# A ViT block kernel: the attention stage with early takes one iteration sooner, and changes to the last expert pass and the output stage

### What is the reference?

```python
h = _L0_tok_ref(x, freq_bands, W)                       # sines and cosines, then one large product
h = concatenate([cls_tok, h], axis=1)                   # 513 tokens
# attention on _layernorm(h), 8 heads of 64 for q and k, 24 for v
h1 = _rmsnorm(x, norm1_w)
q = (h1 @ wq).reshape(b, l, H, DK)
k = (h1 @ wk).reshape(b, l, H, DK)
v = (h1 @ wv).reshape(b, l, H, DV)
qw = einsum('bihd,hdn->bihn', q, w_pos)
qr = einsum('bihn,ijn->bhij', qw, basis)                # relative position, basis depends on j - i
uk = einsum('hd,bjhd->bhj', u_param, k)[:, :, None, :]
vw = einsum('hd,hdn->hn', v_param, w_pos)
vr = einsum('hn,ijn->hij', vw, basis)[None]
scores = einsum('bihd,bjhd->bhij', q, k) * scale + (qr + uk + vr) * scale
attn = softmax(scores, axis=-1)
out = einsum('bhij,bjhd->bihd', attn, v).reshape(b, l, H * DV) @ wo + bo
...
# last stage on _layernorm(h): a second attention, then the experts, 2 of 8 for each image
a = _attn(x, ...)
x = _layernorm_global(a + x, ln1_w, ln1_b)              # mean and variance over all numbers of all images
hmid = _gelu(einsum('bnd,edf->benf', x, fc_w) + fc_b[None, :, None, :])
outs = einsum('benf,efd->bend', hmid, proj_w) + proj_b[None, :, None, :]
m = sum(vals[:, :, None, None] * take_along_axis(outs, idx[:, :, None, None], axis=1), axis=1)
x = _layernorm_global(m + x, ln2_w, ln2_b)
return h + x
```

### What was edited?

Attention: the position copies of tiles 5, 7 and 9 move from ScalarE to VectorE. The product of q for the last two heads goes to PSUM pair 2 in place of pair 0, VectorE adds the bias of tile 0 before it takes the last product, and repeats of k come one product later, the last one after the first tiles of scores. Takes of the next image's first products start one tile sooner on ScalarE, with their two halves in different tiles; the last early take stands ahead of the last put. Experts: the last pass's `down` goes through one half of the tokens and then the other, with adds and statistics for each half. Output: the transposes of the second block read all 128 partitions, and their 64 additional columns are written over afterwards or not read; stores alternate between the SyncE and the ScalarE queue.

```diff
@@ -477,6 +477,7 @@
 
     NG = H1 * NT
     AHEAD = 10
+    SHARED = 4
     LAG = 4
     LATE = 3
     RT, MR, TT = 4, 5, LATE + 1
@@ -488,14 +489,14 @@
     last_in_pair = [max([e for e in range(g) if score_pair(e) == score_pair(g)], default=None) for g in range(NG)]
     slot = lambda h: h if h < SLOTS else h - SLOTS
 
-    by_vector = lambda g: g >= AHEAD and g % 2 == 1
-    vector_parts = lambda n: max(0, (n - AHEAD) // 2)
+    by_vector = lambda g: g > SHARED and g % 2 == 1
+    vector_parts = lambda n: max(0, (n - SHARED) // 2)
     scalar_parts = lambda n: n - vector_parts(n)
     RING = s.RING
     sem = lambda n: s.sem(f"a_{n}")
-    (table_set, image_in, made, hi_done, prod_free, copied_k, part1, rest1, part2, part3, stacked) = (
+    (table_set, image_in, made, hi_done, prod_free, repeated_h, repeated_l, part1, rest1, part2, part3, stacked) = (
         sem("table_set"), sem("image_in"), sem("made"), sem("hi_done"),
-        sem("prod_free"), sem("copied_k"), sem("part1"), sem("rest1"), sem("part2"), sem("part3"),
+        sem("prod_free"), sem("repeated_h"), sem("repeated_l"), sem("part1"), sem("rest1"), sem("part2"), sem("part3"),
         [sem(f"stacked{i}") for i in range(2)])
     (pos_done, pos_out_a, pos_out_d, scores_done, biased, exp_done, flipped, put_a, put_d) = (
         sem("pos_done"), sem("pos_out_a"), sem("pos_out_d"), sem("scores_done"), sem("biased"), sem("exp_done"),
@@ -514,7 +515,7 @@
     EARLY_TILES = {NG - 10: 0, NG - 7: 1, NG - 4: 2}
     LAST_EARLY = EARLY - 1
     early_pair = lambda n, first: (3, 1, 0, 2)[n] if first else 2
-    late_pair = lambda n: (3, 1, 0, 3, 1, 0, 1, 0, 3)[n - EARLY]
+    late_pair = lambda n: (3, 1, 0, 3, 1, 0, 1, 2, 3)[n - EARLY]
     last_late = lambda n, pair: max([m for m in range(EARLY, n) if late_pair(m) == pair], default=None)
 
     after_product = lambda n, w: [g for g in [2 * (n - EARLY) + w - 2] if 0 <= g < AHEAD]
@@ -663,6 +664,8 @@
                         pe.wait_ge(prod_free, b * NP + EARLY)
                     else:
                         wait_position_out(g)
+                    if g == AHEAD:
+                        pe.wait_ge(prod_free, b * NP + last_late(NP, 2) + 1)
                     if g == 0:
                         pe.wait_ge(table_set, 1)
                     if h % G4 == 0 and t == 0:
@@ -678,7 +681,8 @@
                     if g < 2:
                         pe.wait_ge(prod_free, b * NP + last_late(NP, score_pair(g)) + 1)
                     if t == 0:
-                        pe.wait_ge(copied_k, b * 2 * H1 + 2 * h + 2)
+                        pe.wait_ge(repeated_h, b * H1 + h + 1)
+                        pe.wait_ge(repeated_l, b * H1 + h + 1)
                     if last_in_pair[g] is not None:
                         pe.wait_ge(biased, b * NG + last_in_pair[g] + 1)
                     if g == SUMMING[-1] + 2:
@@ -729,6 +733,8 @@
                     if n == EARLY:
                         pe.wait_ge(prod_free, EARLY)
                         pe.wait_ge(image_in, b + 1)
+                    elif late_pair(n) == 2:
+                        wait_position_out(AHEAD)
                     elif last_late(n, late_pair(n)) is None:
                         pe.wait_ge(image_done, b * 2 + 2)
                     else:
@@ -788,7 +794,7 @@
         @block.scalar
         def _(act):
 
-            def take(i, n, pair):
+            def take(i, n, pair, heads=(0, 1)):
 
                 kind, p = PRODS[n]
                 whole = psum2(pair)
@@ -799,10 +805,8 @@
                     if not isinstance(i, int):
                         act.wait_ge(stacked[p], 16 * 3 * G4 * i)
                     act.copy(halves(parts[:, p, 0, :]), whole).then_inc(hi_done, 1)
-                    act.wait_ge(rest1, i * 2 + p + 1)
-                    act.copy(parts[:, p, 1, :], rest[:, :]).then_inc(part2, 1)
                     return
-                for e in range(2):
+                for e in heads:
                     dst = (q if kind == "q" else kh)[0:DK1, 2 * p + e, 0:PADL]
                     act.copy(halves(dst), whole[DK1 * e:DK1 * e + DK1]).then_inc(hi_done, 1)
 
@@ -813,7 +817,11 @@
                     for e in range(2):
                         h = 2 * p + e
                         act.wait_ge(hi_done, i * NHI + first_parts(n) + e + 1)
-                        act.copy(kh[DK1:128, h, 0:PADL], kh[0:DK1, h, 0:PADL].bitcast(F32)).then_inc(copied_k, 1)
+                        act.copy(kh[DK1:128, h, 0:PADL], kh[0:DK1, h, 0:PADL].bitcast(F32)).then_inc(repeated_h, 1)
+
+            def second_part(i, p):
+                act.wait_ge(rest1, i * 2 + p + 1)
+                act.copy(parts[:, p, 1, :], rest[:, :]).then_inc(part2, 1)
 
             def image(b, more):
                 def position_out(g):
@@ -847,27 +855,35 @@
                         position_out(g)
                     take(b, n, late_pair(n))
                     for g in after_product(n, 1):
-                        position_out(g)
-                    repeat(b, n)
+                        if not by_vector(g):
+                            position_out(g)
+                    if n > EARLY:
+                        repeat(b, n - 1)
                 for g in range(NG):
                     if g >= LATE:
                         put(g - LATE)
                     if g + AHEAD < NG and not by_vector(g + AHEAD):
                         position_out(g + AHEAD)
+                    early = EARLY_TILES.get(g - 2) if more else None
+                    if early == 2:
+                        take(b + 1, early, 2, heads=(1,))
                     weigh(g)
+                    if g == 0:
+                        repeat(b, NP - 1)
                     if g == SUMMING[-1]:
                         values_copy(0, 0)
                         values_copy(0, 1)
-                    if more and g - 2 in EARLY_TILES:
-                        take(b + 1, EARLY_TILES[g - 2], 2)
-                        repeat(b + 1, EARLY_TILES[g - 2])
+                    if early in (0, 1):
+                        second_part(b + 1, early)
+                    if more and g - 1 in EARLY_TILES:
+                        take(b + 1, EARLY_TILES[g - 1], 2, heads=(0,))
                 put(NG - 3)
                 put(NG - 2)
-                values_copy(1, 0)
-                put(NG - 1)
                 if more:
                     take(b + 1, LAST_EARLY, 2)
                     repeat(b + 1, LAST_EARLY)
+                values_copy(1, 0)
+                put(NG - 1)
                 values_copy(1, 1)
                 act.wait_ge(values_out, b * 4 + 3)
                 act.copy(s.on_cls[:, :, bass.ds(b, 1)], on[:, :, 0:1]).then_inc(cls_kept, 1)
@@ -875,6 +891,8 @@
             act.wait_ge(pad_set, 5)
             for n in range(EARLY):
                 take(0, n, early_pair(n, True))
+                if PRODS[n][0] == "p":
+                    second_part(0, PRODS[n][1])
                 repeat(0, n)
             with act.Fori(0, B - 1) as b:
                 image(b, True)
@@ -925,9 +943,15 @@
                         return
                     dve.wait_ge(s.lo_done, i * H1 + 2 * p + 2)
                     dve.sem_inc(prod_free, 1)
+
+            def repeat(i, n):
+
+                kind, p = PRODS[n]
+                if kind == "k":
+                    dve.wait_ge(s.lo_done, i * H1 + 2 * p + 2)
                     for e in range(2):
                         h = 2 * p + e
-                        dve.tensor_copy(kl[DK1:128, h, 0:PADL], kl[0:DK1, h, 0:PADL].bitcast(F32)).then_inc(copied_k, 1)
+                        dve.tensor_copy(kl[DK1:128, h, 0:PADL], kl[0:DK1, h, 0:PADL].bitcast(F32)).then_inc(repeated_l, 1)
 
             def image(b, more):
                 def position_out(g):
@@ -964,9 +988,19 @@
                     dve.reciprocal(inv[rows, g % TT:g % TT + 1], total[rows, g % TT:g % TT + 1]).then_inc(total_inv, 1)
 
                 for n in range(EARLY, NP):
+                    for g in after_product(n, 1):
+                        if by_vector(g):
+                            position_out(g)
+                    if n == NP - 1:
+                        add_bias(0)
                     take(b, n, late_pair(n))
+                    if n < NP - 1:
+                        repeat(b, n)
                 for g in range(NG):
-                    add_bias(g)
+                    if g:
+                        add_bias(g)
+                    if g == 2:
+                        repeat(b, NP - 1)
                     if g >= LATE:
                         put(g - LATE)
                     if g + AHEAD < NG and by_vector(g + AHEAD):
@@ -978,10 +1012,12 @@
                     if more and g == 29:
                         load_image(b + 1)
                 invert(NG - 1)
-                for g in range(NG - LATE, NG):
-                    put(g)
+                put(NG - 3)
+                put(NG - 2)
                 if more:
                     take(b + 1, LAST_EARLY, 2)
```

(63 more changed lines are left out.)

### What does the profiler show before the change?

One profiled execution on the slowest core, in us unless ns is written; L12 is line 12 of the kernel. 1 busy time (PEld: TensorE's weight loads), 2 busy tenths in 40 slices (PEclk: granted clock), 3 DMA queues, 4 the chain that ended last, 5 costly groups with the idle time before them and its releaser, 6 DMA issues. The chain is left out here.

```text
span 1028.6 us, 20033 instructions
## 1 busy us (share of the span) xinstructions
PE 911.2 (89%) x6459; PEld 798.0 (78%) x6459; DVE 721.2 (70%) x1690; ACT 653.4 (64%) x1223; POOL 141.9 (14%) x204
## 2 busy tenths in 40 slices
PE   5999999999987898889887988799699995799995
PEld 5899999999975777567666766677498874799993
DVE  7899979979833885478637864697566245688764
ACT  5766757848625886588748864797553332686661
POOL 1000000000000244114411431054300000000000
PEclk9999999999988999999999999999799997799995
DMA  8003100089703684269416951596300120533101
GB/s 264 22 21 96 37 31 25 31 129 154 119 17 109 191 278 128 66 188 295 136 52 184 290 157 35 166 299 186 104 1 1 32 77 16 163 108 108 55 1 62
DMA packets 83798, 114.06 MB, mean 111 GB/s; under 512 B 12271, under 2 KB 44476, under 8 KB 83724
## 3 DMA queue, kind: packets, MB, share of 16 engines
q1 hardware_dynamic: 83724, 113.18, 39.8%
HBM read 62.31 MB, written 47.67 MB: 107 GB/s over the span
## 5 line engine op out<-in xcount | busy, mean ns | idle before, releaser
L400 PE MATMUL psum<-w,feat 128*128 128x192 f32 x960 | 168.2, 330 | 13.7 <-ACT feat L330 10.2
L400 PEld LDWEIGHTS psum<-w,feat 128*128 128x128 f32 x960 | 156.9, 192 | 14.6 <-issue 10.1
L615 POOL TENSOR_SCALAR a_scores<-a_scores,a_inv 112x514 f32<-112x514 f32 (+1 forms) x160 | 112.9, 707 | 290.8 <-DVE a_inv L964 290.3
L949 DVE CUSTOM_DVE_ANT_0 a_scores<-psum,a_bias 112x514 f32<-112x514 f32 (+1 forms) x160 | 109.8, 688 | 49.2 <-PE psum L688 42.1
L837 ACT ACTIVATE a_scores<-a_scores,a_least 112x514 f32<-112x514 f32 (+1 forms) x160 | 116.6, 729 | 13.7 <-DVE a_least L949 13.1
L418 PE MATMUL psum<-w_parts,parts 128*128 128x384 f32 x368 | 113.5, 373 | 3.3 <-DVE parts L232 2.8
L701 PE MATMUL psum<-ident,a_scores 112*112 112x112 f32 (+1 forms) x800 | 102.3, 260 | 14.1 <-DVE a_probsT L959 8.2
L330 ACT ACTIVATE feat<-turn 128x1024 f32<-128x1024 f32 (+1 forms) x60 | 58.4, 974 | 85.7 <-DVE turn L215 53.9
L688 PE MATMUL psum<-a_kh,a_q 128*112 128x258 f32 (+1 forms) x320 | 101.2, 337 | 7.1 <-DVE a_q L919 4.2
L701 PEld LDWEIGHTS psum<-ident,a_scores 112*112 112x112 f32 (+1 forms) x800 | 77.5, 136 | 35.6 <-POOL a_scores L615 18.4
L642 PE MATMUL psum<-h1T,place 96*128 (+3 forms) x320 | 86.9, 410 | 13.3 <-DVEq L912 6.9
(11 more groups left out here) (285 smaller groups left out, 1822.6 us busy)
## 6 DMA issues: line engine op xcount, KB each, us to landing
shear<-a_pos SPq DMA_DIRECT2D x128, 224.9 KB, 3.7
a_bias<-shear SPq DMA_DIRECT2D x128, 224.4 KB, 3.8
shear<-zero SPq DMA_DIRECT2D x20, 448.9 KB, 16.4
e_fc<-in_e_fc_dram SPq DMA_DIRECT2D x16, 384.0 KB, 3.9
x<-in_xT_dram SPq DMA_DIRECT2D x20, 256.0 KB, 3.0
e_proj<-in_e_proj_dram SPq DMA_DIRECT2D x8, 576.0 KB, 5.3
shear<-a_pos SPq DMA_DIRECT2D x32, 130.5 KB
a_bias<-shear SPq DMA_DIRECT2D x32, 130.3 KB
```

The lines of the kernel that those rows point to most:

```text
L400: mm = pe.matmul(sums[m][:, 0:D], feat[:, r, j, 0, 128 * m:128 * m + 128], w[:, k, :], start=begins, stop=ends)
L615: pool.tensor_scalar(row, row, inv[0:TILES[g % NT][1], g % TT:g % TT + 1], 1.0, ALU.mult, ALU.mult).then_inc(weighed, 1)
L949: dve.tensor_tensor_reduce(halves(scores[0:r, g % TT, 0:PADL]), psum2(score_pair(g), r), halves(bias[0:r, g % MR, :]), -1.0 / 8, BIG, ALU. ...
```

### What were the times without the change?

| what | value |
|---|---|
| median of 3 runs | 1031.65 us (1026.73 to 1033.01) |
| the profiled execution | 1030.35 us, its span 1028.6 us |
| busy share TensorE, VectorE, ScalarE, GpSimd | 89%, 70%, 64%, 14% |
| mean granted clock | 0.949 of full speed |
| position copy on ScalarE (L824) | 100 times, mean 589 ns |
| position copy waits: TensorE L671 for ScalarE L824 | 14.2 us in all |
| transposes of a tile (L701) for VectorE's put (L959) | 8.2 us as the releaser of most of 14.1 us idle |
| last adds of the experts start, last aggregate ends | 1004.25 us, 1008.19 us: 3.94 us |
| granted clock in the output stage, 1009 to 1029 us | 0.50 |

### Faster or slower?

The kernel now needs 2.6% less time.

The changed kernel takes 1004.59 us (median of 4 runs, 999.73 to 1011.46) against 1030.06 us (median of 4, 1026.73 to 1033.01): a ratio of 0.9744, interval 0.9696 to 0.9793, about 25.5 us less. That lies just under the range of the forecast.

A forecast was written before the change was run, and what follows sets the result against it. TensorE was taken to bound the steady stage, leaving its idle time, about 11 us per image, as room. 12 + 3.6 + 1.8 + 0.3 - 1.6 = 16.1 us off 1031.65 gave 1015.5 us, between 1006 and 1025.

The forecast's parts named there:

- the early takes: Turns between images, last tiles: splitting ScalarE's takes of the next image's products returns about 1.2 us in each of three turns, 3.6 us.
- the start of the scores: Turn between images: three copies moved to VectorE, a later last repeat and an earlier first score save 3 us per image, 12 us.
- the output transposes: Output stage: sixteen of 32 transposes double their columns from 64 to 128, at 0.1 us each, costing 1.6 us more.
- ScalarE's wait for VectorE's rest: Last tiles of an image: ScalarE stands 0.76 us inside a take with tiles queued behind it; splitting the takes should cure this.
- what could undo the gain: Attention: the wait only moves, as VectorE's added copies delay its own takes; with wider transposes costing 2.4 us, about 1032 us.
- The attention sum: Attention: 12 us from the turn between images plus 3.6 us from splitting the early takes, 15.6 us saved.
- The experts: After the last expert matmul: the first half's adds and statistics move under the second half's matmuls, 1.8 us off.
- The second store queue: Output stage: saves 0.3 us at most, since stores leave as often as VectorE finishes them.

### Why the direction was right and the size was not

The forecast was 1015.5 us, between 1006 and 1025. The direction held. The time, 1004.59 us, fell below the range, and three of the five terms were wrong in size or in cause: the early takes, the start of the scores and the output transposes.

**The main cause is that ScalarE copies the first halves of the next image's products out of PSUM one tile sooner.** With the early takes changed alone the kernel took 11.6 us less (ratio 0.9889); with the same change but the old order at the very end, 17.3 us less (0.9849). In the trace each of the three image turns became 4.6 us shorter behind tile 27, the 28th of an image's 40 tiles (39.1 to 34.5 us); that is 13.7 of the 18.9 us between the traces of before and after. I had priced this at 1.2 us per turn. The step that failed named ScalarE's wait for VectorE's rest, 0.76 us, as the cost, and splitting the takes as the cure. With the two halves set apart and the first half not moved, that wait was gone, ScalarE stood 1.6 us for VectorE at the exponential ahead of it in its place, and the kernel took 1031.24 us against 1031.56: nothing.

What costs is the other direction of the same exchange. VectorE can compute the rest of a product only once ScalarE's copy is there, and TensorE can write the next early product only once VectorE's rest has freed the PSUM pair that they all use. VectorE stood 1.18, 0.99 and 0.98 us in the three early takes of each turn, and TensorE behind it 1.24, 1.05 and 1.69 us at its products. With the two halves only set apart these waits were the same; with the copy a tile sooner VectorE doesn't wait, and of TensorE's 4.0 us 0.7 is left. Its idle time behind tile 27 falls by 2.9 us, 8.6 us in three turns. That is the part that the runs tie to the edit.

The other 1.7 us per turn are clock: TensorE's busy time there falls from 33.05 to 31.31 us, with 1.00 granted in place of 0.96. In the kernel before each of the three turns has 3.4 us at half clock; in the traces of the changed kernel and of both variants with the sooner copy, none has. But the variant with the halves set apart and the one with only the start of the scores changed are at full clock in two turns of three as well, with TensorE idle as long as before. So the sooner copy isn't the only thing that moves the clock there. The forecast had no term for the clock, though both stretches that it worked from showed 0.94.

**The start of the scores was priced too high in what it keeps, and for the wrong reason.** I took 3 us per image, 1.8 of it from three position copies that go from ScalarE to VectorE. The first bias did come 4.1 us sooner (24.1 to 20.0 us after the first v product in the second image), but at tile 6 the lead was 1.5 us and at tile 27 1.1 us. In the changed kernel VectorE does a take of 1.41 us between the bias of tile 0 and that of tile 1, and the position copy of tile 11 comes only after them; TensorE stood 1.63 us for it. From the first score to the bias of tile 6 TensorE was idle 3.3 us in place of 1.4. So most of the lead turned into a new wait behind VectorE, which I had named as what could undo the gain, but not all of it. Moving only the three position copies gave a ratio of 0.9976 (0.9942 to 1.0009), with tile 27 no sooner. What is left comes from the product in the other PSUM pair and the changed order of bias, takes and repeats, which no run told apart. Changed alone, the whole start took 10.1 us off, and part of that is clock as well: 1.6 us behind tile 27 in each of two turns, where the edits do nothing.

**The attention sum came out right by luck, as errors cancelled.** 12 us for the start and 3.6 us for the early takes, 15.6 us, was forecast, and the pair of traces shows 15.8 us to the end of attention. By the traces the three image turns give 4.6 us each behind tile 27, 13.7 us, in place of 3.6; and the start gives 1.1, 1.6 and 2.6 us in images two to four, while the first image of the profiled execution lost 3.7 us to tile 27, with 20.1 us at half clock between its first v product and tile 27 against 13.7 us before. The parts do not add up cleanly, since the clock behind tile 27 is gained by either of them: the second image went from 105.2 to 101.1 us with the early takes alone, to 102.4 us with the start alone, and to 99.5 us with both.

**The output transposes had the wrong sign.** I added 1.6 us for the doubled columns. They got 5.4 us faster, which is 7 us of difference to the sum. With attention as a whole near its forecast, that is the largest part of the 10.9 us by which the time lies below 1015.5 us. The full-height transposes alone took 4.2 us off the median (ratio 0.9966, 0.9926 to 1.0006), which the times can't tell from nothing; the trace can, with 5.91 us for the 32 transposes in place of 11.28. The durations do what I assumed: 474 ns with 128 columns, 365 ns with 64. But the pace of the stream isn't the duration. A 64-row transpose and a 128-row one in turn took 0.70 us per pair at a granted clock of 0.50; two 128-row ones take 0.45 us at the same clock (loads of 0.226 us, one behind the other), as the load no longer stands for 0.22 us. In the changed kernel the clock rose to 1.00 at 1003.6 us, within the stream, where it had stayed at 0.50 to the end before.

The Trainium skill (TensorE: Matmul & The Clock Gate, "Part 3: Packing small matmuls — row/col tiling") says that a weight load overlaps a running matmul only when their row groups differ. This trace doesn't agree: loads on the same 128 rows ran without a gap under the matmuls, and the load that stood was the 64-row one behind a 128-row one. The same section also lets a load run ahead when it goes to a background weight buffer; whether these loads did, the trace doesn't show.

**The experts were about right.** 1.8 us was forecast for the adds and statistics in halves. From the end of the last `down` matmul to the first matmul of the mean the traces show 4.6 us before and 3.0 us after, 1.6 us. No run changed this alone; the variant with only the early takes shows the same 4.6 us as before. The second store queue, priced at 0.3 us at most, was not tried alone: the last store begins 0.02 us after its data in place of 0.16 us, and the end of the span comes 2.8 us after that in place of 2.1.

By the runs of the parts, 11.6 us for the early takes, 10.1 for the start, 4.2 for the transposes, and 1.6 by the trace for the experts make 27.5 us against a measured 25.5. What stays open is how much of each median is clock. The four runs of the changed kernel have mean granted clocks of 0.949, 0.963, 0.956 and 0.962 with spans of 1009.7, 1001.5, 1004.1 and 997.9 us: the spread among them is as large as the effects of the smaller parts, and why one execution has 10.2 us of half clock behind attention and another none isn't shown.

### What carries over to other kernels?

Where two engines share a take, the one copying out of PSUM and the other computing the rest, find out from the trace which of the two waits ends in a wait of the engine that bounds the stage before you price either. Setting apart the half that waited 0.76 us gave nothing; moving the half that VectorE waited 1.18 us for, and TensorE behind VectorE 1.24 us, took 2.9 us of TensorE's idle time out of each turn. Count a first tile that starts sooner only by what is left some tens of tiles later: here 4.1 us of lead became 1.1. And price a stream of small transposes by its pitch and by the idle time of the weight loads, not by the duration of one.

### What did the runs show of the hardware that I had not expected?

- The full-height transposes, with twice the columns in every second one, take 0.185 us each (5.91 us for 32) against 0.35 us (11.28 us for 32). The cost was the idle time of 0.22 us before each 64-row load that followed a 128-row one, 16 times; the 128-row load behind a 64-row one did not stand. It isn't the 64 rows by themselves: in the trace of before 32 matmuls with 64-row loads only (L464) ran at a pitch of 0.09 us, at full clock, with no gap between the loads. Nor is it any change of rows: loads of 96 and 97 rows in turn (L642) stood under 0.1 us where they waited for no other engine. Why the step from 128 to 64 rows costs this isn't shown.
- A stream of transposes did get the full clock, 3.7 us after its start. The windows of the kernel after, at its end:

```profile
1000.00:1002.00 2.00, 2.00 (x10) 2.00 (x11) 0.69 (x3) 2.00 (x3) 0.00 (x0) 0.50 0.00 0
1002.00:1004.00 2.00, 2.00 (x13) 2.00 (x12) 1.76 (x4) 0.05 (x1) 0.00 (x0) 0.59 0.49 173
1004.00:1006.00 2.00, 1.78 (x16) 1.32 (x14) 2.00 (x5) 0.00 (x0) 0.00 (x0) 1.00 0.68 220
```

  Of the kernel before, with TensorE nearly as busy by the same measure:

```profile
1016.00:1018.00 2.00, 2.00 (x7) 1.01 (x6) 1.15 (x3) 0.18 (x1) 0.00 (x0) 0.50 0.28 98
1024.00:1026.00 2.00, 1.90 (x7) 0.81 (x6) 1.12 (x3) 0.00 (x0) 0.00 (x0) 0.50 0.51 175
```

  In both TensorE counts as busy for nearly all of the time; until the clock rose the weight loads were busy for all of it in the one, and are for half in the other. The variant with only the full-height transposes changed shows the rise too, 4.5 us after the start of the stream, while in all six traces with the transposes of two heights the clock stays at 0.50 to the end of the stream. The Trainium skill (TensorE: Matmul & The Clock Gate, "Part 4: PE-mode transpose") says that the full clock does not engage for transposes made by TensorE's transpose mode. The trace before agrees with it; the trace after does not, if its transposes, which the trace calls MATMUL, ran in that mode.
- An edit can gain or lose clock in a stretch where it does nothing: the start of the scores, changed alone, made TensorE's busy time behind tile 27 1.6 us shorter in two turns of three, with the idle time there the same.
